# Neighbour sums: target numbers read from PSUM, turned and gathered sums moved into the group's sum bank

**Trace summary.** One profiled execution on the slowest core, in us unless ns is written; L12 is line 12 of the kernel. 1 busy time (PEld: TensorE's weight loads), 2 busy tenths in 40 slices (PEclk: granted clock), 3 DMA queues, 4 the chain that ended last, 5 costly groups with the idle time before them and its releaser, 6 DMA issues. The chain is left out here.

```text
span 8598.0 us, 246320 instructions
## 1 busy us (share of the span) xinstructions
PE 6683.0 (78%) x82992; PEld 5865.8 (68%) x82992; DVE 6743.3 (78%) x18115; ACT 3142.4 (37%) x6071; POOL 4299.0 (50%) x3956
## 2 busy tenths in 40 slices
PE   3777566666648999999968999699964777777776
PEld 3444566666548999999967888688853555555555
DVE  5999555555548999999978888688865888888886
ACT  1000111111126666666645666466631111111111
POOL 2888777777700000000004666266634777777774
PEclk7666899889959999999978999899985555565555
DMA  6322444444313333333323343234436222222222
GB/s 95 47 44 44 109 110 110 107 110 110 98 39 112 97 97 96 98 97 97 96 62 104 102 103 101 78 101 103 102 64 40 54 53 54 53 54 53 54 53 45
DMA packets 742088, 697.61 MB, mean 81 GB/s; under 512 B 421094, under 2 KB 547046, under 8 KB 741496
## 3 DMA queue, kind: packets, MB, share of 16 engines
q1 hardware_dynamic: 614008, 539.53, 24.3%
q0 software_dynamic: 126704, 150.92, 10.0%
q10 hardware_dynamic: 912, 0.20, 0.0%
HBM read 639.58 MB, written 50.66 MB: 80 GB/s over the span
## 5 line engine op out<-in xcount | busy, mean ns | idle before, releaser
L837 POOL DMA_INDIRECT soft_G<-soft,soft_idx x1568 | 1479.7, 944 | 541.1 <-issue 473.5
L1800 POOL DMA_INDIRECT sage_chunk_rows<-sage_rows,chunk_src x672 | 1049.0, 1561 | 681.0 <-PE ps L1835 405.6
L837 POOL DMA_INDIRECT msg_G<-msg_src,msg_idx x1176 | 1110.5, 944 | 365.1 <-issue 353.6
L1844 ACT ACTIVATE sage_G<-ps 128x384 bf16<-128x384 f32 (+1 forms) x2100 | 1018.0, 485 | 675.3 <-PE ps L1855 674.0
L692 POOL MEMSET acc<- 96x1280 f32 x30 | 34.4, 1163 | 2354.0 <-POOLq L2231 2118.2
L1773 DVE TENSOR_SCALAR sage_ohd<-iota,sage_cols 128x256 bf16<-128x256 bf16 x4116 | 917.2, 285 | 195.7 <-PE ps L1867 193.8
L1855 PE MATMUL ps<-T,sage_ohT 128*128 128x192 bf16 x8232 | 1041.9, 248 | 30.5 <-DVE sage_ohT L1767 29.4
L1867 PE MATMUL ps<-sage_G,sage_ohd 128*128 128x192 bf16 x8232 | 1020.2, 245 | 0.0
L1647 PE MATMUL ps<-att_far,att_ohT 128*128 128x65 bf16 x15582 | 927.6, 194 | 102.9 <-DVE att_ohT L1586 52.7
L1647 PE MATMUL ps<-acc,att_ohT 128*128 128x65 bf16 x15582 | 923.8, 194 | 3.5 <-issue 3.4
L1647 PEld LDWEIGHTS ps<-att_far,att_ohT 128*128 128x128 bf16 x15582 | 680.7, 98 | 152.9 <-DVE att_ohT L1586 71.9
(11 more groups left out here) (484 smaller groups left out, 14278.8 us busy)
## 6 DMA issues: line engine op xcount, KB each, us to landing
sage_rows<-srow SPq DMA_DIRECT2D x336, 320.0 KB, 3.5
acc<-pair_rows SPq DMA_DIRECT2D x196, 448.0 KB, 3.8
att_rows<-pair_rows SPq DMA_DIRECT2D x147, 448.0 KB, 3.8
msg_edge<-edge_attr SPq DMA_DIRECT2D x196, 256.0 KB
msg_row<-dst_rows SPq DMA_DIRECT2D x196, 256.0 KB
soft_row<-dst_rows SPq DMA_DIRECT2D x196, 256.0 KB
soft_G<-soft,soft_idx POOLq DMA_INDIRECT x1568
sage_rows<-srow SPq DMA_DIRECT2D x84, 288.0 KB, 3.4
```

Source lines behind the costliest of these rows:

```text
L837: eng.indirect_dma_start(B["G"][h][:, j, :], None, src_table, bass.IndirectOffsetOnAxis(ap=B["idx"][h][:, j:j + 1], axis=0)).then_inc(gath ...
L1800: pool.indirect_dma_start(chunk_rows[n % 2][:, j, :], None, sage_rows, bass.IndirectOffsetOnAxis(ap=chunk_src[:, n, j:j + 1], axis=0)).the ...
L1844: act.activation(G[s % RING][:, 0:m, :], ps[:, s % RING, 0:m * 3 * D].rearrange("p (c n) -> p c n", c=m), ACT.Copy).then_inc(S["taken"], 1)
```

**Starting point.**

| what | value |
|---|---|
| time, median of 3 executions (lowest to highest) | 8605.94 us (8601.61 to 8608.28) |
| the profiled execution's own time | 8599.76 us |
| span of its trace | 8598.0 us |
| busy in the span: PE, PEld, DVE | 6683.0 us (78%), 5865.8 us (68%), 6743.3 us (78%) |
| busy in the span: ACT, POOL | 3142.4 us (37%), 4299.0 us (50%) |
| first start of an `ohd` comparison, last start | 4559.7 us, 6339.3 us |

**Reference program.**

```python
def _sage_conv(h, src, dst, W_l, b_l, W_r, num_nodes):
    msgs = h[src]
    agg = jax.ops.segment_sum(msgs, dst, num_segments=num_nodes)
    deg = jax.ops.segment_sum(jnp.ones((src.shape[0],), h.dtype), dst, num_segments=num_nodes)
    mean = agg / jnp.maximum(deg, 1.0)[:, None]
    return mean @ W_l + b_l + h @ W_r
h = jax.nn.relu(_sage_conv(x, src, dst, W1_l, b1_l, W1_r, n))
out = jax.nn.relu(_sage_conv(h, src, dst, W2_l, b2_l, W2_r, n))
```

**Modification.** The 256 target numbers 1 to 256, in bf16 and the same in every partition, are built once by two transposes in PSUM bank 7; the comparison that makes `ohd` reads them there and no longer from `iota256` in SBUF. Bank 7 is so taken. The turned sums and the chunk's sums go into the bank in which the group itself was summed (5 or 6): the turned ones over columns 0 to 255, the chunk's into columns 384 to 511. The waits and the lags of the flow follow from that.

```diff
@@ -1711,7 +1711,7 @@
         def slot_sums(name):
 
             with ExitStack() as scope:
-                S = {n: scope.enter_context(nc.semaphore(f"{name}_{n}")) for n in "ohT ohd gathered taken summed red turned added coff coh csum cadd".split()}
+                S = {n: scope.enter_context(nc.semaphore(f"{name}_{n}")) for n in "numbers targets ohT ohd gathered taken summed red turned added coff coh csum cadd".split()}
                 chunk_in = gathered[0:2]
                 rows_in = [scope.enter_context(nc.semaphore(f"{name}_rows_in{k}")) for k in range(RING)]
                 cols_in = [scope.enter_context(nc.semaphore(f"{name}_cols_in{k}")) for k in range(2)]
@@ -1730,6 +1730,11 @@
                     def _(dve):
                         move_bases(dve, True)
 
+                targets = ps[:, 7, 0:SB // 2].bitcast(BF16)
+
+                def sums_of(s):
+                    return 5 + s // STEPS
+
                 with nc.Fori(0, rounds) as r:
                     with ExitStack() as inner:
                         def buf(n, shape, dt=F32, k=2):
@@ -1740,6 +1745,7 @@
                         chunk_rows, chunk_off = buf("chunk_rows", [P, TPC, 3 * D], BF16), buf("chunk_off", [P, TPC], BF16)
                         chunk_oh = buf("chunk_oh", [P, TPC // 2, P, 2], BF16)
                         G, red = buf("G", [P, 2, 3 * D], BF16, RING), buf("red", [P, 2, D])
+                        numbers = buf("numbers", [P, 2], BF16, 1)[0]
 
                         def batch(i, s):
                             n = min(2 * BATCH, NSB - 2 * (s % STEPS)) * P
@@ -1770,7 +1776,7 @@
                                 dve.wait_ge(cols_in[s // STEPS], (i + 1) * 16)
                             need(dve, S["summed"], n - RING + 1)
                             for c in range(m):
-                                ins = dve.tensor_scalar(ohd[s % RING][:, c, :], iota256[:], cols[s // STEPS][:, 2 * q + c:2 * q + c + 1], None, ALU.is_equal)
+                                ins = dve.tensor_scalar(ohd[s % RING][:, c, :], targets, cols[s // STEPS][:, 2 * q + c:2 * q + c + 1], None, ALU.is_equal)
                             ins.then_inc(S["ohd"], 1)
 
                         def dve_reduce(dve, i, s):
@@ -1779,7 +1785,7 @@
                                 return
                             need(dve, S["turned"], g - 1)
                             dve.wait_ge(S["summed"], n + 1)
-                            view = ps[:, 5 + s // STEPS, 0:6 * D].rearrange("p (h k d) -> p h d k", h=2, d=D)
+                            view = ps[:, sums_of(s), 0:6 * D].rearrange("p (h k d) -> p h d k", h=2, d=D)
                             dve.tensor_reduce(red[s // STEPS][:], view, AX, ALU.add).then_inc(S["red"], 1)
 
                         def dve_add(dve, i, s):
@@ -1789,9 +1795,10 @@
                             first = dve.value_load(gbase_i[0:1, bass.ds(g, 1)], min_val=0, max_val=N)
                             dve.wait_ge(S["turned"], g + 1)
                             need(dve, S["added"], g)
-                            dve.wait_ge(S["cadd"], g + 1)
+                            need(dve, S["cadd"], g)
+                            dve.wait_ge(S["csum"], g + 1)
                             w = acc[0:D, bass.ds(first, SB)]
-                            dve.tensor_tensor(w, w, ps[0:D, 7, 0:SB], ALU.add).then_inc(S["added"], 1)
+                            dve.tensor_tensor(w, w, ps[0:D, sums_of(s), 0:SB], ALU.add).then_inc(S["added"], 1)
 
                         def pool_chunks(pool):
                             for n in range(XG):
@@ -1817,23 +1824,22 @@
                                 return
                             first = dve.value_load(base_i[0:1, bass.ds(n + (C - XG), 1)], min_val=0, max_val=N)
                             dve.wait_ge(S["csum"], n + 1)
-                            need(dve, S["added"], n)
+                            dve.wait_ge(S["added"], n + 1)
                             need(dve, S["cadd"], n)
                             w = acc[0:D, bass.ds(first, P)]
-                            dve.tensor_tensor(w, w, ps[0:D, 7, SB:SB + P], ALU.add).then_inc(S["cadd"], 1)
+                            dve.tensor_tensor(w, w, ps[0:D, sums_of(s), 6 * D:6 * D + P], ALU.add).then_inc(S["cadd"], 1)
 
                         def pe_chunk(pe, i, s):
                             n, k, j = i * 2 + s // STEPS, s // STEPS, s % STEPS
                             if j >= TPC:
                                 return
                             if j == 0:
-                                need(pe, S["added"], n)
-                                need(pe, S["cadd"], n)
+                                pe.wait_ge(S["red"], n + 1)
                                 pe.wait_ge(S["coh"], n + 1)
                                 pe.wait_ge(chunk_in[k], (i + 1) * (16 * TPC))
                             for part in range(3):
-                                ins = pe.matmul(ps[0:D, 7, SB:SB + P], chunk_rows[k][:, j, part * D:(part + 1) * D], chunk_oh[k][:, j // 2, :, j % 2],
-                                                start=(j == 0 and part == 0), stop=(j == TPC - 1 and part == 2))
+                                ins = pe.matmul(ps[0:D, sums_of(s), 6 * D:6 * D + P], chunk_rows[k][:, j, part * D:(part + 1) * D], chunk_oh[k][:, j // 2, :, j % 2],
+                                                start=(j == 0 and part == 0), stop=(j == TPC - 1 and part == 2), skip_group_check=True)
                             if j == TPC - 1:
                                 ins.then_inc(S["csum"], 1)
 
@@ -1861,10 +1867,10 @@
                             pe.wait_ge(S["taken"], n + 1)
                             pe.wait_ge(S["ohd"], n + 1)
                             if q == 0:
-                                need(pe, S["red"], g - 1)
+                                need(pe, S["cadd"], g - 1)
                             for c in range(m):
                                 for half in range(2):
-                                    ins = pe.matmul(ps[:, 5 + s // STEPS, half * 3 * D:(half + 1) * 3 * D], ohd[s % RING][:, c, half * P:(half + 1) * P], G[s % RING][:, c, :],
+                                    ins = pe.matmul(ps[:, sums_of(s), half * 3 * D:(half + 1) * 3 * D], ohd[s % RING][:, c, half * P:(half + 1) * P], G[s % RING][:, c, :],
                                                     start=(q == 0 and c == 0 and half == 0), stop=(q == STEPS - 1 and c == m - 1), skip_group_check=True)
                             ins.then_inc(S["summed"], 1)
 
@@ -1873,11 +1879,9 @@
                             if q != STEPS - 1:
                                 return
                             pe.wait_ge(S["red"], g + 1)
-                            need(pe, S["added"], g)
-                            pe.wait_ge(S["cadd"], g + 1)
                             hold(pe)
                             for half in range(2):
-                                ins = pe.transpose(ps[0:D, 7, half * P:(half + 1) * P], red[s // STEPS][:, half, :], ident[:])
+                                ins = pe.transpose(ps[0:D, sums_of(s), half * P:(half + 1) * P], red[s // STEPS][:, half, :], ident[:])
                             ins.then_inc(S["turned"], 1)
 
                         with nc.Block() as block:
@@ -1888,7 +1892,9 @@
 
                             @block.vector
                             def _(dve):
-                                flow(dve, (0, dve_one_hots), (18, dve_chunk), (11, dve_reduce), (21, dve_add), (33, dve_chunk_add))
+                                dve.tensor_copy(numbers[:], iota_p1[:]).then_inc(S["numbers"], 1)
+                                dve.wait_ge(S["targets"], 1)
+                                flow(dve, (0, dve_one_hots), (18, dve_chunk), (6, dve_reduce), (22, dve_add), (47, dve_chunk_add))
                                 dve.drain()
                                 next_slots(dve, 12)
                                 move_bases(dve, False)
@@ -1903,7 +1909,11 @@
 
                             @block.tensor
                             def _(pe):
-                                flow(pe, (0, pe_gather), (2, pe_sum), (16, pe_turn), (23, pe_chunk))
+                                pe.wait_ge(S["numbers"], 1)
+                                for half in range(2):
+                                    ins = pe.transpose(targets[:, half * P:(half + 1) * P], numbers[:, half:half + 1].broadcast_to([P, P]), ident_b[:])
+                                ins.then_inc(S["targets"], 1)
+                                flow(pe, (0, pe_gather), (2, pe_sum), (10, pe_turn), (35, pe_chunk))
 
                         with nc.Block() as block:
                             @block.gpsimd
```

**Estimate beforehand.** TensorE sets the pace before; VectorE was to become the limit, 16.7 + 3.2 = 19.9 us a group plus about 0.6 us of waits, some 20.5 to 21.5 us. Over 84 groups 50 to 135 us more: 8700 us, range 8600 to 8860.

**Effect.** Slower: a run takes 1.2% more time than it did.

| kernel | median us (lowest to highest) | ratio to the kernel before, 95% interval |
|---|---|---|
| before | 8603.78 (8600.65 to 8608.28) | 1 |
| after | 8705.11 (8700.51 to 8711.72) | 1.0118 [1.0100, 1.0135] |

A forecast was written before the change was run, and what follows sets the result against it.

The forecast's parts named there:

- The main step: VectorE's 49 `ohd` comparisons a group: a PSUM source halves the rate to 0.5 ns an element, about 65 ns each, 3.2 us a group.
- No fixed price of PSUM: VectorE's comparison: no fixed cost added for a PSUM source, since float32 took 412 and 417 ns for 256 elements.
- VectorE as the limit of a group: VectorE in the two calls: 19.9 us of work and about 0.6 us of unfillable waits make a group 20.5 to 21.5 us.
- the change moves sums between banks at no cost on TensorE: Turned and chunk's sums, moved out of bank 7: no time added on TensorE.
- The sum: VectorE a group: 16.7 + 3.2 = 19.9 us, about 0.6 us of waits; over 84 groups 50 to 135 us more.
- The rival: `ohd` comparison no longer meets GpSimd in SBUF, stays near 285 ns, small waits vanish: about 8580 us; chance of faster 0.14.

**Why the prediction was right, and where it missed.**

The kernel after took 8705 us, 101 us more than before; the prediction was 8700, in a range from 8600 to 8860. The main step held, one step failed, and the nearness of the total is in part luck. A group here is 25 steps of `slot_sums`, and there are 84 in its two calls; the chunk's steps are 8 of them, in which TensorE also sums the gathered edges.

**Main cause.** The comparison by which VectorE makes `ohd`, the one-hot matrix by target, 49 times a group, lost half of its rate when its source moved to PSUM. With that comparison alone reading SBUF again, and all else as changed, the kernel took 8628 us: 77 of the 101 us. In the kernel before, with the numbers still in SBUF but as float32, the comparison took 348 ns and the kernel 8754 us: a slower comparison is enough, without a PSUM source or a moved sum. The prediction put the loss at 65 ns a comparison, 0.5 in place of 0.25 ns an element. Measured: 0.48 ns an element (334 ns for 256 numbers, 273 for 128), 52 ns more in the mean (285 to 337 ns), 63 ns more from one to the next (0.195 to 0.258 us). The rule is in the Trainium skill, "VectorE: DVE Perf Modes", section "Why PSUM operands drop a tier": a mode that reads one tensor through both of VectorE's ports to SBUF isn't open to an operand in PSUM, to which VectorE has one read port, so that two elements a cycle are the most from there. An estimate by that page's clock of 0.96 GHz, from four elements a cycle to two, is 256 / 2 / 0.96 - 256 / 4 / 0.96 = 67 ns; the trace is a little under it, with 52 to 63 ns.

**No fixed price of PSUM.** The prediction added none, because float32 operations from either memory took the same time (412 and 417 ns). That held: 128 numbers from PSUM take 273 ns, as 256 numbers from SBUF do at twice the rate (274, the median). The Trainium skill, "VectorE: DVE Perf Modes", section "The TRN2 errata — SBUF-src ops pay a fixed extra latency per instruction", has a table with 58 cycles of fixed cost for a source in SBUF and 120 for one in PSUM, by which the comparison would take another 65 ns, as an estimate; here it did not, and the measurement decides.

**VectorE as the limit of a group, at 20.5 to 21.5 us.** A group took 20.97 us. The make-up differs. The prediction had 19.9 us of work and 0.6 us of waits that can't be filled. VectorE was busy for 19.45 us a group (556.3 us in the 28.6 groups of a window of 600 us), waited 0.88 us for TensorE in the chunk's steps, where its ring of buffers was full, and paused 0.5 us ahead of the two additions to `acc`. TensorE in turn waited 0.82 us a group for `ohT`, the one-hot matrix by source, elsewhere; before it was next to nothing (0.5 us in the whole window). So neither engine is busy all the time. That VectorE's waits aren't slack to fill was seen when the one-hot matrix of the chunk was made 6 steps earlier, among those waits: the wait for the ring fell by 5.2 us in the window, the pause ahead of the turned sums' addition rose by 4.8, and the ratio to before stayed at 1.0116 (1.0118).

**The step that missed: "the change moves sums between banks at no cost on TensorE".** With the comparison back in SBUF the moved sums with their lags still cost 24 us (8628 us; 8604 before), as waits of TensorE. In the shared bank the addition of the turned sums (the group's own, transposed by TensorE) has to wait until the chunk's matmuls have ended, so both additions stand one behind the other after the chunk's steps and take, with pauses, 1.56 us of VectorE's time, just ahead of the next `ohT`; TensorE waited 0.35 us a group for it. With the chunk's addition alone 3 steps later the kernel took 8607 us (ratio 1.0004), and the wait was 0.09 us. Before, the two additions stood 10 us apart. The prediction counted VectorE's work in a group and not where in the group it stands. As for why the order is forced, the Trainium skill, "PSUM — Partial Sum Buffer", section "Terms", says that two engines at once on one bank and the same quadrant of 32 partitions are an error, TensorE's writes beside VectorE's reads as well. No run here shows that.

**The sum.** The near hit is in part luck. The work of VectorE was 0.45 us a group under the sum (19.45, not 19.9), and its waits and pauses were 0.9 over it (1.5, not 0.6). The sum also started from 19.9 us for a group before, counted from the instructions in one window, where the folds give 19.66; from there its 20.5 to 21.5 us would have been 70 to 155 us more, not 50 to 135. And the 77 us and the 24 us don't add up in any order. The 24 us are measured with a fast comparison. With a slow one the moved sums seem to cost next to nothing: the kernel before with float32 numbers is 49 us slower than the changed one, and its comparisons, 11 ns longer each, make 45 us of that by an estimate (11 ns x 49 x 84). The late addition with the PSUM source, which could have told, wasn't tried.

**The rival.** The prediction named one, in which the comparison keeps near 285 ns because it no longer meets GpSimd in SBUF. It failed on the rate. What it builds on is there in part: with the source alone changed and the lags the same, the comparisons run within 329 to 353 ns from PSUM and from 265 to 504 from SBUF, and GpSimd's gathers take 1075 in place of 1205 ns. But GpSimd only waited the longer for TensorE, 836 in place of 682 us. And the 8580 us given for this case rested on no row: TensorE's matmuls before were already busy for 99.88 of 100 us.

**What to carry to other kernels.**

Before an operand of VectorE moves to PSUM, look at its rate per element in the trace: here a bf16 comparison of a tensor with a scalar had a rate to lose (0.25 to 0.48 ns an element), a float32 operation on two tensors had not (417 and 412 ns). Where two engines are as near each other as here (99.9 and 84.2 us busy in 100) and a ring of a few buffers stands between them, the busy time over a window doesn't settle it: look for where in the loop the second engine's extra work stands, and put it behind, not ahead of, the buffer that the first one needs next. One addition of 0.28 us put behind it was worth some 20 us here. Work moved into an engine's waits gained nothing here, as a full ring made it wait again.

**What the runs showed of the hardware that was not expected.**

Reading the source from PSUM takes the spread out of VectorE's comparisons: with all else the same they take 265 to 504 ns from SBUF (263 to 525 in the kernel before) and 329 to 353 from PSUM. GpSimd's indirect DMA issue beside them gets faster, but by less than the change as a whole shows: 1561 ns in the mean before, 1205 with the changed banks and lags and the source still in SBUF, 1075 with the source in PSUM too, and 1014 with half as many numbers from PSUM. So the order of the work did more than the source. With float32 numbers in SBUF and the banks and lags of before it was 1633 ns. That VectorE's fast reads of SBUF and GpSimd hinder each other would explain both the spread and the gathers; it was not tried by itself.
